# Heads with the copy ahead of later exps and the query norm as scale of the exp; SiLU of two feed-forwards in one ScalarE operation

**Trace summary.** The page is one execution under the profiler, slowest core; times in us unless marked ns, Lnnn a source line. Parts: engine busy times, 40 slices in busy tenths (PEclk is TensorE's granted clock), DMA queues, the critical chain, the costliest instruction groups (busy, mean ns, idle before and its releaser), DMA issues.

```text
span 2928.1 us, 44459 instructions
## 1 busy us (share of the span) xinstructions
PE 2703.4 (92%) x15310; PEld 2143.6 (73%) x15310; DVE 2040.2 (70%) x3012; ACT 1446.3 (49%) x2950; POOL 1462.7 (50%) x1052
## 2 busy tenths in 40 slices
PE   6899999999989899778978999999999898997888
PEld 4688888888867677557757888888888666775576
DVE  4799999999964333544567999999999543435345
ACT  5555555555545332453364655555555444224533
POOL 2366666666640334464423666666666303335643
PEclk9999999999999899999989999999999899999999
DMA  3344443444434223106523444444444242221064
GB/s 98 109 158 141 157 148 141 164 141 153 152 96 129 79 79 80 43 5 181 152 61 130 160 141 158 147 141 164 141 153 152 87 126 76 79 79 36 15 190 123
DMA packets 163480, 348.64 MB, mean 119 GB/s; under 512 B 19808, under 2 KB 21600, under 8 KB 162656
## 3 DMA queue, kind: packets, MB, share of 16 engines
q1 hardware_dynamic: 156096, 334.57, 35.5%
q10 hardware_dynamic: 7200, 11.68, 1.1%
HBM read 343.15 MB, written 3.01 MB: 118 GB/s over the span
## 4 chain that ended last, share of the span: by engine, by line
PE 76%; DVE 13%; ACT 6%; issue 3%; DMA 1%; POOL 0%; ACTq 0%; DVEq 0%; SPq 0%; POOLq 0%
PE ps L336 14%; PE ps L338 14%; PE ps L337 14%; PE ps L890 4%; PE ps L912 4%; PE ps L913 4%; PE ps L914 4%; PE ps L878 3%; PE ps L895 3%; PE ps L1295 2%; PE ps L1296 2%; PE ps L866 2%; DVE ps L1078 2%; DVE s_tok L1132 1%; DVE hs L1102 1%
## 5 line engine op out<-in xcount | busy, mean ns | idle before, releaser
L414 POOL TENSOR_TENSOR w_lo<-raw,w_hi 128x512 fp32r<-128x512 f32 x576 | 843.7, 1473 | 749.4 <-ACT w_hi L407 748.8
L407 ACT ACTIVATE w_hi<-raw 128x512 fp32r<-128x512 f32 (+1 forms) x660 | 413.6, 628 | 562.0 <-PE ps L338 279.9
L336 PE MATMUL ps<-xl,w_hi 128*128 128x512 f32 x1472 | 600.0, 408 | 53.5 <-DVE xl L501 28.7
L337 PE MATMUL ps<-xh,w_lo 128*128 128x512 f32 x1472 | 584.0, 397 | 0.0
L338 PE MATMUL ps<-xh,w_hi 128*128 128x512 f32 x1472 | 583.9, 397 | 0.0
L1078 DVE TENSOR_TENSOR_SCAN ps<-eL,ident 128x512 f32<-128x512 f32 x256 | 460.4, 1799 | 0.5
L993 ACT ACTIVATE Xd<-Xk,to_end 128x64 f32<-128x64 f32 x768 | 222.2, 338 | 359.6 <-DVE Xk L1070 359.6
L336 PEld LDWEIGHTS ps<-xl,w_hi 128*128 128x128 f32 x1472 | 283.1, 192 | 118.7 <-issue 32.4
L1190 POOL TENSOR_TENSOR yacc<-yacc,ysq 128x512 f32<-128x512 f32 x112 | 144.3, 1289 | 435.7 <-ACT ysq L1011 435.7
L338 PEld LDWEIGHTS ps<-xh,w_hi 128*128 128x128 f32 x1472 | 282.2, 192 | 61.8
L337 PEld LDWEIGHTS ps<-xh,w_lo 128*128 128x128 f32 x1472 | 283.4, 193 | 55.3 <-issue 0.5
(11 more groups left out here) (233 smaller groups left out, 5005.2 us busy)
## 6 DMA issues: line engine op xcount, KB each, us to landing
raw<-in_wf SPq DMA_DIRECT2D x576, 256.0 KB, 4.2
eL<-step_decay SPq DMA_DIRECT2D x128, 512.0 KB, 4.1
eC<-chunk_decay SPq DMA_DIRECT2D x128, 384.0 KB, 4.6
raw<-in_wi SPq DMA_DIRECT2D x168, 256.0 KB, 2.6
q_scale<-in_q_scales SPq DMA_DIRECT2D x84, 256.0 KB, 3.4
xt<-in_x ACTq DMA_DIRECT2D x3, 1024.0 KB, 7.8
fx<-in_x ACTq DMA_DIRECT2D x2, 1024.0 KB, 5.2
out_x<-xo ACTq DMA_DIRECT2D x8, 256.0 KB, 2.3
```

Of the source, the lines that this page charges most:

```text
L336: pe.matmul(out, hi, xlo, start=first, stop=False)
L337: pe.matmul(out, lo, xhi, start=False, stop=False)
L407: act.activation(m.w_hi[:, n % RING, :], src, ACT.Copy).then_inc(s.hi_ready, 1)
L414: pool.tensor_tensor(m.w_lo[:, n % RING, :], src, m.w_hi[:, n % RING, :].bitcast(F32), ALU.subtract).then_inc(s.lo_ready, 1)
```

**Starting point.**

- time, median of 3 runs (lowest to highest): 2938.89 us (2932.83 to 2939.89)
- the profiled execution's own time: 2929.89 us
- its span: 2928.1 us
- PE busy: 2703.4 us, 92%
- PEld (weight loads) busy: 2143.6 us, 73%
- DVE busy: 2040.2 us, 70%
- POOL busy: 1462.7 us, 50%
- ACT busy: 1446.3 us, 49%
- mean granted TensorE clock: 0.969 of full speed
- one pair of heads in steady state (the exps of a 512-key unit in the chain, 1248.76 us to 1260.06 us): 11.3 us

**Computes.**

```python
# attention: 16 heads of 64, 4 key/value heads
q = q / max(norm(q), 1e-12)                  # per token and head
k = k / max(norm(k), 1e-12) * key_temp
q, k = rope(q), rope(k)
scores = where(causal, q @ k.T * 64 ** -0.5, -max)
out = softmax(scores) @ v @ w_o.T
# feed-forward, FF = 1792, weights ternary (scales per row) or int4 (scales per group)
h = silu(x @ gate.T) * (x @ up.T)
y = silu(h @ down.T) * mix + x               # as the kernel joins the layers
```

**Patch.** In the heads, ScalarE does the copy of unit n-3 before the exp of unit n. Rotated queries stay unnormalised; their squared norms are summed with tokens on the partitions (rows of two heads side by side, 8 columns for a tile of 512 tokens), and the inverse is the scale of the exp and a factor of the negated maximum, one small VectorE multiply per unit. The rows of 512 keys are scaled by VectorE and the others, as before, by GpSimd. The norm of the last query tile is issued after the first scores. In the feed-forwards SiLU is one ScalarE operation, and VectorE has one operation less per stage and per output tile. Function tables are loaded by a one-column operation ahead of the waits in the LayerNorms and at the ends of the scan's groups. Loops of the feed-forwards and of the attention are written out, which is left out below, as are names and semaphores that only follow.

```diff
@@ -175,16 +177,13 @@
             m.PT = sb("PT", [P, 2, 2, T], scope=inner)
+            m.row_max = sb("row_max", [P, 4, 2], scope=inner)
             m.nmax = sb("nmax", [P, 4, 2], scope=inner)
...
         m.fs = sb("fs", [P, 2 * MF + KX], scope=scope)
-        m.fh = sb("fh", [P, MF], scope=scope)
-        m.fc = sb("fc", [P, MF], scope=scope)
-        m.fd = sb("fd", [P, KX], scope=scope)
-        m.th = sb("th", [P, 2, T], scope=scope)
         m.gs = sb("gs", [P, 2, T], scope=scope)
...
@@ -465,6 +463,11 @@
+def load_table(act, m, function, column):
+
+    act.activation(m.unused[:, column:column + 1], m.eps[:, 0:1], function)
+
+
 def ln_act(act, m, s, b, which, prepare):
@@ -473,6 +476,7 @@
         act.wait_ge(s.stored, b * KX * 16 + 1)
+    load_table(act, m, ACT.Sqrt, u)
     act.wait_ge(s.ln_mm, u * 2 + 2)
@@ -1036,10 +1040,12 @@
         if o.ends:
+            load_table(act, m, ACT.Sqrt, 2 * (NB + o.J))
             act.wait_ge(s.ms_mm, o.J + 2)
...
                            scale=float(HID) / (INTER // NJ)).then_inc(s.sd_ready, 1)
+            load_table(act, m, ACT.Silu, 2 * (NB + o.J) + 1)
         if o.old:
...
@@ -1273,13 +1277,7 @@
     o = Stage(eng, b, kind)
-    for f in (0, 1):
-        stage(o, f, f)
-    with eng.Fori(0, LOOPED) as i:
-        body = Stage(eng, b, kind, i)
-        for f in (2, 3):
-            stage(body, f, f + i * 2)
-    for f in (MF - 2, MF - 1):
+    for f in range(MF):
         stage(o, f, f)
...
@@ -1347,9 +1345,9 @@
         if f >= 2:
-            act.wait_ge(s.ff_gs, o.h + (f - 1))
-        act.activation(m.th[:, f % 2, :], m.ps[:, FG + f % 2, :], ACT.Tanh,
-                       scale=column(m.fh, col) if kind == 0 else 0.5).then_inc(s.ff_tanh, 1)
+            act.wait_ge(s.ff_h, o.h + (f - 1))
+        act.activation(m.gs[:, f % 2, :], m.ps[:, FG + f % 2, :], ACT.Silu,
+                       scale=column(m.fs, col) if kind == 0 else 1.0).then_inc(s.ff_gs, 1)
         if make_next[1:]:
@@ -1363,8 +1361,8 @@
     for k in range(KX):
-        act.activation(m.gg[:, k, :], m.ps[:, FDN + k, :], ACT.Tanh,
-                       scale=m.fd[:, k:k + 1] if kind == 0 else 0.5).then_inc(s.fo_tanh, 1)
+        act.activation(m.gg[:, k, :], m.ps[:, FDN + k, :], ACT.Silu,
+                       scale=m.fs[:, 2 * MF + k:2 * MF + k + 1] if kind == 0 else 1.0).then_inc(s.fo_g, 1)
     if kind == 1:
@@ -1386,11 +1384,6 @@
         dve.wait_ge(s.fs_loaded, (b + 1) * 16)
-        dve.tensor_scalar(m.fh[:, :], m.fs[:, 0:MF], 0.5, None, ALU.mult).then_inc(s.fs_ready, 1)
-        dve.scalar_tensor_tensor(m.fc[:, :], m.fs[:, 0:MF], 0.5, m.fs[:, MF:2 * MF], ALU.mult,
-                                 ALU.mult).then_inc(s.fs_ready, 1)
-        dve.tensor_scalar(m.fd[:, :], m.fs[:, 2 * MF:], 0.5, None, ALU.mult).then_inc(s.fs_ready, 1)
-        dve.wait_ge(s.fs_ready, (b + 1) * 3)
     else:
@@ -1402,14 +1395,11 @@
-        dve.wait_ge(s.ff_tanh, o.h + (f + 1))
-        dve.scalar_tensor_tensor(m.gs[:, f % 2, :], m.th[:, f % 2, :], 1.0, m.ps[:, FG + f % 2, :],
-                                 ALU.add, ALU.mult).then_inc(s.ff_gs, 1)
         dve.wait_ge(s.ff_gs, o.h + (f + 1))
...
         dve.wait_ge(s.ff_hh, o.h + (max(f - 1, 0) + 1))
-        dve.scalar_tensor_tensor(m.hf[:, f % 2, :], m.gs[:, f % 2, :], column(m.fc, col) if kind == 0 else 0.5,
-                                 m.ps[:, FU + f % 2, :], ALU.mult, ALU.mult).then_inc(s.ff_h, 1)
+        dve.scalar_tensor_tensor(m.hf[:, f % 2, :], m.ps[:, FU + f % 2, :], column(m.fs, MF + col) if kind == 0 else 1.0,
+                                 m.gs[:, f % 2, :], ALU.mult, ALU.mult).then_inc(s.ff_h, 1)
         dve.wait_ge(s.ff_hh, o.h + (f + 2))
@@ -1421,14 +1411,10 @@
         x, mix, out = (m.fx, m.sT, m.sT) if kind == 0 else (m.sT, m.s2, m.xo)
-        dve.wait_ge(s.fo_tanh, u + (k + 1))
-        dve.scalar_tensor_tensor(m.gt[:, k, :], m.gg[:, k, :], 1.0, m.ps[:, FDN + k, :],
-                                 ALU.add, ALU.mult).then_inc(s.fo_gt, 1)
+        dve.wait_ge(s.fo_g, u + (k + 1))
+        dve.tensor_tensor(m.gt[:, k, :], m.gg[:, k, :], mix[:, k, :], ALU.mult).then_inc(s.fo_gt, 1)
         dve.wait_ge(s.fo_gt, u + (k + 1))
-        dve.scalar_tensor_tensor(m.gg[:, k, :], m.gt[:, k, :], m.fd[:, k:k + 1] if kind == 0 else 0.5,
-                                 mix[:, k, :], ALU.mult, ALU.mult).then_inc(s.fo_g, 1)
-        dve.wait_ge(s.fo_g, u + (k + 1))
-        dve.tensor_tensor(out[:, k, :], m.gg[:, k, :], x[:, k, :], ALU.add).then_inc(s.fo_x, 1)
+        dve.tensor_tensor(out[:, k, :], m.gt[:, k, :], x[:, k, :], ALU.add).then_inc(s.fo_x, 1)
@@ -1563,7 +1549,13 @@
         pe.wait_ge(s.n_ready, count + 1)
-        pe.matmul(m.ps[:, B_NM, :], m.blk[:, :], m.qsq[:, parity, :], start=True, stop=True).then_inc(s.nm_mm, 1)
+        if count - row < MK:
+            mm = pe.matmul(m.ps[:, B_NM, :], m.blk[:, :], m.qsq[:, parity, :], start=True, stop=True)
+        else:
+            for c in range(NC):
+                mm = pe.matmul(m.ps[:, B_NM, 2 * c:2 * c + 2], m.qsq[:, parity, c * P:(c + 1) * P], m.blk[:, 0:P:HD],
+                               start=True, stop=True)
+        mm.then_inc(s.nm_mm, 1)
         pe.wait_ge(s.t_sin, count + 1)
@@ -1584,13 +1576,11 @@
             norm(row, 0)
-    with pe.Fori(0, MQ // 2) as i:
+    for i in range(MQ // 2):
         o = AttBody(pe, b, i)
...
             conv_q(o, f)
-    norm(row + (NF - 1), 1)
-
     first = number(pe, b * N_UNITS)
@@ -1610,7 +1600,10 @@
         t, i = unit(n)
-        pe.wait_ge(s.p_scaled, first + (n + 1))
+        if i == NC - 1:
+            pe.wait_ge(s.wide_scaled, pairs + (t + 1))
+        else:
+            pe.wait_ge(s.p_scaled, pairs * (NC - 1) + (n - t))
         if n:
@@ -1636,6 +1629,8 @@
             scores(now)
+        if now == 0:
+            norm(row + (NF - 1), 1)
         if middle is not None:
@@ -1699,14 +1694,15 @@
         act.wait_ge(s.n_clamped, count + 1)
-        act.activation(m.nn[:, :], m.ps[:, B_NM, :], ACT.Sqrt).then_inc(s.n_ready, 1)
+        cols = T if count - row < MK else 2 * NC
+        act.activation(m.nn[:, 0:cols], m.ps[:, B_NM, 0:cols], ACT.Sqrt).then_inc(s.n_ready, 1)
...
     norm(row)
-    with act.Fori(0, MQ // 2) as i:
+    for i in range(MQ // 2):
         o = AttBody(act, b, i)
@@ -1720,13 +1716,13 @@
-        i = unit(n)[1]
+        t, i = unit(n)
         act.wait_ge(s.s_max, first + (n + 1))
...
             ins = act.activation(m.Pm[:, n % 4, r, 0:(i + 1) * P], m.ps[:, B_S + 2 * (n % 2) + r, 0:(i + 1) * P], ACT.Exp,
-                                 bias=m.nmax[:, n % 4, r:r + 1], accum_out=m.p_sum[:, n % 4, r:r + 1])
+                                 bias=m.nmax[:, n % 4, r:r + 1], scale=m.rq[:, t, i, r:r + 1], accum_out=m.p_sum[:, n % 4, r:r + 1])
         ins.then_inc(s.p_ready, 1)
@@ -1743,10 +1739,10 @@
     for now, middle, late in in_units((0, 3, 5)):
+        if middle is not None:
+            copy(middle)
         if now is not None:
             exponentials(now)
-        if middle is not None:
-            copy(middle)
         if late is not None and late % NC == NC - 1:
...
@@ -1778,46 +1774,66 @@
         dve.wait_ge(s.t_sin, count + 2)
-        dve.tensor_tensor(m.ta[:, :], m.ta[:, :], m.tb[:, :], ALU.add).then_inc(s.t_sum, 1)
+        dve.tensor_tensor(dst, m.ta[:, :], m.tb[:, :], ALU.add).then_inc(s.t_sum, 1)
+
+    def inverse_norm(count, cols, dst):
+
         dve.wait_ge(s.n_ready, count + 2)
-        dve.tensor_scalar(m.n_safe[:, :], m.nn[:, :], 1e-12, None, ALU.max).then_inc(s.n_clamped, 1)
+        dve.tensor_scalar(m.n_safe[:, 0:cols], m.nn[:, 0:cols], 1e-12, None, ALU.max).then_inc(s.n_clamped, 1)
         dve.wait_ge(s.n_clamped, count + 2)
-        dve.reciprocal(m.rn[:, :], m.n_safe[:, :]).then_inc(s.n_rec, 1)
-        dve.wait_ge(s.n_rec, count + 1)
-        if is_k is not None:
-
-            dve.tensor_scalar(m.rn[:, :], m.rn[:, :], m.temp[:, 0:1], HD ** -0.5, ALU.mult, ALU.mult
-                              ).then_inc(s.k_scaled, 1)
-            dve.wait_ge(s.k_scaled, b * MK + (is_k + 1))
+        return dve.reciprocal(dst, m.n_safe[:, 0:cols])
+
+    def final_k(count, parity, t):
+
+        rotated(count, parity, m.ta[:, :])
+        inverse_norm(count, T, m.rn[:, :]).then_inc(s.n_rec, 1)
+        dve.wait_ge(s.n_rec, b * MK + (t + 1))
+        dve.tensor_scalar(m.rn[:, :], m.rn[:, :], m.temp[:, 0:1], HD ** -0.5, ALU.mult, ALU.mult
+                          ).then_inc(s.k_scaled, 1)
+        dve.wait_ge(s.k_scaled, b * MK + (t + 1))
         dve.wait_ge(s.t_sum, count + 1)
-        dve.tensor_tensor(dst, m.ta[:, :], m.rn[:, :], ALU.mult).then_inc(s.q_final, 1)
+        dve.tensor_tensor(m.kf[:, t, :], m.ta[:, :], m.rn[:, :], ALU.mult).then_inc(s.q_final, 1)
+
+    def final_q(count, parity, t):
+
+        rotated(count, parity, m.qf[:, t, :])
+        dve.wait_ge(s.t_sum, count + 1)
```

(66 more changed lines are left out.)

**Predicted.** TensorE, 92% busy, was taken to bound most of the span, with gains only where it waits. Heads 22, their start 9, feed-forward ends 10 and LayerNorms 4 sum to 45 us: 2939 to 2894 us, range 2872 to 2918.

**Effect.** Change in run time: -1.4%.

The changed kernel takes 2895.01 us (median, 2891.78 to 2895.88), the kernel before in the same comparison 2936.22 us: ratio 0.9857, 95% interval 0.984 to 0.9874. That is 41.2 us less. Two later medians of the same kernel before were 2933.19 and 2933.77 us, so a difference of some 3 us between medians of different series says nothing.

The account below looks back on a forecast made before the run.

Parts of the forecast that it names:

- Steady state of the heads: Heads: with the copy ahead of the exp, a pair takes 9.9 us for 11.3 us; 22 us over 16 pairs.
- Start of the heads: Last query tile before the heads: loses its 3.35 us reciprocal, 0.69 us product and most of the clamp; 4.5 us twice, 9 us.
- Ends of the feed-forwards: Four feed-forward ends: one 0.70 us VectorE operation per column tile leaves the chain; 2.5 of 2.8 us stay, 10 us.
- one 0.70 us operation leaves the chain in each of four: Ends of all four feed-forwards: one VectorE operation per column tile leaves the chain, 2.8 us each, of which 2.5 us stay.
- Table loads: Four LayerNorms: a 1.28 us table load leaves each chain, less the small load operation; 4 us.
- Nothing for the scan, SiLU in the bodies and the loops: Feed-forward bodies, scan's group ends, written-out loops: SiLU and table loads hide behind TensorE and VectorE; no gain given.
- The other side: Heads: two copies and two scalings join every pair's chain, nothing leaves; 59 us on top, 23 us gained elsewhere, 2975 us; slower 0.04.

**Why the prediction was right, and which of its terms were not.**

**The whole.** The forecast was 2894 us for 2939, by a shorter steady state and start of the heads (22 and 9 us) and shorter ends of the feed-forwards with their LayerNorms (14 us). The kernel took 2895.0 us for 2936.2, ratio 0.9857. That the sum came within 1 us is partly luck: the stages of the two traces differ by 34.7 us and not by 45, and the rest of the measured 41.2 us is that the traced execution of the old kernel was a fast one. The stages give 22.2 us in the steady state of the heads, 6.5 at their start, 5.4 at the ends of the feed-forwards and 2.7 for the table loads, less 2.1 that the prediction did not have. **The main cause is the heads, and in them two edits together**: ScalarE copies the transposed weights before it takes the later exps, and VectorE scales the 512-key rows. The old kernel with only these two was 25.0 us faster (ratio 0.9914). With the copy ahead alone it was 10.5 us faster; the full change with only the copy put back behind the exps gained nothing (ratio 0.9991); the full change with only the scaling put back on GpSimd was 11.1 us slower than the full change. No run undoes the one-operation SiLU, the early table loads or the written-out loops alone; what is said of them below is read from the two traces and is not shown by a run.

**Steady state of the heads, 1.4 us a pair: right.** A pair went from 11.30 to 9.95 us, and first exp to last copy from 91.5 to 80.4 us in each batch, 22.2 us in both. The reading behind it was that TensorE's 1.14 us waits for the copy, two a pair, come from an exp standing in ScalarE's order before the copy. Those waits are gone. What the reading did not say is that the copy ahead makes the scaling the next link: 3.12 us on GpSimd for two rows of 512 keys, 0.88 us on VectorE. The prediction took VectorE's scaling for a cost only, 0.7 us each, or 1.14 us beside a busy GpSimd; it took 0.48 us each, with GpSimd idle in the chain shown (its scalings end at 1244.67 us and begin again at 1249.01, VectorE's start at 1246.10), and was worth 11 us. A part of these 11 us is the granted clock, which without the scaling on VectorE stayed at 0.84 and 0.93 in the second and third 10 us of the heads, and with it was 1.00. What keeps it up is not shown.

**Start of the heads, 9 us for the last query tile's reciprocal, product and clamp: the size was off.** The first exp comes 3.1 and 3.4 us earlier, not 4.5 each. The 3.35 us reciprocal and the product are gone; the 8-column clamp and inverse, the factor on the maximum and one score unit ahead of the norms stand there instead. And it is paid back: exps with the inverse norm as scale take 772 ns where they took 683, the maximum needs another 0.16 us operation, and the pair is 0.4 us longer than with normalised queries (9.95 against 9.55 us). From the LayerNorm's reciprocal to the last copy the two edits alone took 326.7 and 326.3 us, the full change 326.1 and 325.9, so the 1/|q| part of the change, with the loops written out beside it, gained about half a microsecond a batch.

The exp of 512 columns in the steady state, changed kernel (busy us, mean ns):

```profile
L1724 ACT ACTIVATE Pm<-ps,nmax,rq 128x512 f32<-128x512 f32 x14 | 10.8, 772 | 0.7 <-DVE nmax L1825 0.3
```

The same in the kernel before:

```profile
L1728 ACT ACTIVATE Pm<-ps,nmax 128x512 f32<-128x512 f32 x14 | 9.5, 683 | 15.4 <-DVE nmax L1815 15.4
```

The Trainium skill, page "ScalarE: Activation LUTs", section "What ACT_TABLE_LOAD costs", says that each per-partition operand of an activation adds about 93 ns; here it is 89 ns (772 less 683).

**Ends of the feed-forwards, 10 us in four: half of it came.** At the two second feed-forwards the operation left the chain as read, 2.8 of the 4.0 us there and 3.2 us at the kernel's end. At the two first feed-forwards nothing came: from the output's first SiLU to the next LayerNorm's reciprocal it took 18.8 and 18.9 us before, 19.3 and 19.0 after. The failed step is "one 0.70 us operation leaves the chain in each of four": GpSimd subtracts the attention's first weight tiles just then, and three of VectorE's operations with both inputs in SBUF take 1.64 to 1.76 us instead of 0.69. The operation removed read PSUM and was a quick one, 0.61 us in the chain; VectorE won 1.7 us and the LayerNorm's products, at the lower level of the granted clock (1.2 GHz) for longer, gave it back (variance products 3.71 to 5.55 and 5.28 us). With GpSimd made to wait until the feed-forward's output was written, the changed kernel was another 14.7 us faster (2880.3 us) and the stage took 13.8 and 13.7 us; the old kernel won only 3.7 us by it. The Trainium skill, page "SBUF — State Buffer", section "Who interferes with whom", says that a VectorE instruction with two SBUF inputs contends with a GpSimd instruction that reads SBUF, and one with a single SBUF input, outside VectorE's two-port modes, does not. The traces agree: beside GpSimd's subtraction the old kernel's operation with both inputs in SBUF took 1.63 us and the one with its other input in PSUM 0.68 us.

**Table loads, 4 us in four LayerNorms: two of four.** Ahead of the scans the 1.28 us load was in the chain and its removal shows (1.5 us at the kernel's start, 1.2 of the 4.0 us between the batches). Ahead of the attentions the old kernel's load already ran at 963.2 us, while the products went on to 965.2 us, and hid. The row read was one LayerNorm's, and was taken for all four.

**Nothing for the scan, SiLU in the bodies and the loops: right.** From the LayerNorm's reciprocal to the scan's last square root (834.7 us a batch, 57% of the span together, not the two thirds named above) the two kernels are within 0.2 us of each other. The second feed-forward's body took 127.3 and 127.4 us. Between scan and first feed-forward one batch lost 3.2 us (16 small products in 3.68 us for 1.97, at a granted clock of 0.50 for 1.00, and the feed-forward's products at 0.43 us for 0.23 until 874.1 us) and the other won 2.0. There the old kernel's chain had a 1.28 us table load ahead of the first SiLU and the new one's has none; TensorE had waited 0.3 us for what hung on it, so giving it nothing was right.

**The other side, 2975 us, by copy and scaling joining the chain of every pair and nothing leaving it.** The scaling did join it, the copy did not. What it had wrong is that nothing would leave: the exps and the copy left.

**What to carry to other kernels.**

Where an engine works in program order, an operation that others wait for goes ahead of one that is not yet due; then look for what the new order makes it wait for, since that link is the next edit (here the order alone gave 10.5 us, and 25.0 us with the scaling moved to the quicker engine). Edits that meet in one chain do not add, so take one out of the finished kernel as well as putting it alone into the old one: taken out of the finished kernel, the same order cost 36.8 us. A row of one stage stands for the other stages of its kind only if the other engines do the same there: the same operation was worth 2.8 us where GpSimd was idle and nothing where it worked.

**What was not expected of the hardware.**

- VectorE scaled 128x512 float32 in SBUF in 484 ns, GpSimd in 1.56 us.
- A GpSimd subtraction slowed VectorE's operations with both inputs in SBUF to 2.5 times (0.69 to 1.76 us) and its clamp, with one input in SBUF, from 0.42 to 1.14 us (at 1208.61 and 1195.57 us of the old kernel), and holding it back was worth more (14.7 us) than the VectorE time that it cost (about 3 us in each batch).
- The granted clock right after the first exp differed with the order of work in the heads, the same in both batches: full after 10 us with both edits, in the old kernel too; no higher than 0.94 in any of the first three 10 us with one of the two alone; 0.50, 0.96 and 1.00 with neither. It stays open why.
- The granted clock of short stretches between stages differed between kernels that do the same there (0.50 and 1.00 at the scan's end), worth up to 3 us each; it stays open what decides it.
